# Scores of a slot's two heads issued separately in the first and the last attention round of a decoder-block kernel

**Profiler page.** One profiled execution on the slowest core, in us unless ns is written; L12 is line 12 of the kernel. 1 busy time (PEld: TensorE's weight loads), 2 busy tenths in 40 slices (PEclk: granted clock), 3 DMA queues, 4 the chain that ended last, 5 costly groups with the idle time before them and its releaser, 6 DMA issues. The chain is left out here.

```text
span 1828.8 us, 30943 instructions
## 1 busy us (share of the span) xinstructions
PE 1704.4 (93%) x9410; PEld 886.2 (48%) x9410; DVE 1320.4 (72%) x3721; ACT 830.2 (45%) x2962; POOL 705.8 (39%) x903
## 2 busy tenths in 40 slices
PE   6689999999999999999999999999999988489996
PEld 2354555555555555555555555555555444233332
DVE  2566787878787878787878878787878674565553
ACT  0454645454545454545464646454546451122321
POOL 2344444444443434343434444444434331024342
PEclk9889999999999999999999999999999989689999
DMA  5000101000010101010101010100000405299996
GB/s 203 24 1 12 35 26 36 24 28 31 23 36 23 36 14 45 11 47 11 47 11 47 11 47 11 47 11 36 11 36 12 192 13 230 90 345 373 372 370 201
DMA packets 45220, 145.48 MB, mean 80 GB/s; under 512 B 3632, under 2 KB 3888, under 8 KB 44912
## 3 DMA queue, kind: packets, MB, share of 16 engines
q1 hardware_dynamic: 38000, 127.02, 18.1%
q0 software_dynamic: 7168, 17.83, 4.1%
HBM read 118.08 MB, written 26.76 MB: 79 GB/s over the span
## 5 line engine op out<-in xcount | busy, mean ns | idle before, releaser
L419 POOL TENSOR_SCALAR ex<-ex,rden 128x128 f32<-128x128 f32 (+1 forms) x512 | 403.8, 804 | 528.9 <-DVE cmul L694 528.9
L477 ACT ACTIVATE ex<-psum,low 128x128 f32<-128x128 f32 (+1 forms) x1024 | 417.1, 422 | 398.3 <-DVE low L685 398.2
L939 PE MATMUL psum<-wqkv_sb,xnT 128*128 128x512 f32 x768 | 356.4, 608 | 7.0 <-DVE rope L676 6.2
L685 DVE TENSOR_REDUCE low<-psum 128x2 f32<-128x256 f32 (+1 forms) x512 | 259.5, 549 | 58.2 <-PE psum L972 58.2
L939 PE MATMUL psum<-wo_sb,oT 128*128 128x512 f32 x512 | 226.7, 596 | 3.8 <-DVE oT L830 3.4
L703 DVE SCALAR_TENSOR_TENSOR diff<-ex,cmul 128x128 f32<-128x128 f32 (+1 forms) x512 | 190.8, 434 | 42.7 <-POOL ex L419 42.6
L939 PEld LDWEIGHTS psum<-wqkv_sb,xnT 128*128 128x128 f32 x768 | 140.6, 193 | 161.9 <-issue 161.8
L477 ACT ACTIVATION_READ_ACCUMULATOR ex<-psum,low 128x1 f32 x1024 | 211.7, 207 | 0.0
L398 POOL TENSOR_SCALAR ve<-mv 128x1 f32<-128x1 f32 x96 | 22.0, 229 | 377.4 <-DVE mv L650 377.2
L485 ACT COPY diffT<-psum 128x384 f32<-128x384 f32 x256 | 111.3, 495 | 90.1 <-PE psum L949 88.5
L939 PEld LDWEIGHTS psum<-wo_sb,oT 128*128 128x128 f32 x512 | 95.5, 191 | 113.4 <-issue 109.2
(11 more groups left out here) (170 smaller groups left out, 2412.9 us busy)
## 6 DMA issues: line engine op xcount, KB each, us to landing
w_slot<-wexp SPq DMA_DIRECT2D x32, 1536.0 KB, 16.8
w_slot<-wexp SPq DMA_DIRECT2D x32, 768.0 KB, 18.7
table<-row SPq DMA_DIRECT2D x16, 576.0 KB, 2.8
xt<-x SPq DMA_DIRECT2D x16, 512.0 KB, 3.2
ct<-ctx SPq DMA_DIRECT2D x16, 512.0 KB, 3.2
x<-x SPq DMA_DIRECT2D x16, 512.0 KB, 3.2
out<-x SPq DMA_DIRECT2D x16, 512.0 KB, 2.7
wqkv_sb<-wqkv SPq DMA_DIRECT2D x3, 1024.0 KB, 8.2
```

What stands on the lines that cost most here:

```text
L419: ins = nc.gpsimd.tensor_scalar(ex[:, j % 2, 2 * h, s], ex[:, j % 2, 2 * h, s], rden[:, j % 2, k:k + 1], None, ALU.mult)
L477: ins = nc.scalar.activation(ex[:, j % 2, q, s], psum[:, q, s], ACT.Exp, bias=low[:, j % 2, k:k + 1], scale=-1.0, accum_out=den[:, j % 2, ...
L685: ins = vec.tensor_reduce(low[:, j % 2, at:at + 2], psum[:, 2 * h:2 * h + 2, t * P:P + 2 * t * P], AX.X, ALU.min)
L939: return nc.tensor.matmul(out_, lhsT, rhs, start=start, stop=stop)
```

**Old kernel.**

| | value |
|---|---|
| median of three runs | 1828.99 us (1827.99 to 1829.15) |
| profiled execution | 1830.6 us, span 1828.8 us, mean granted TensorE clock 0.97 |
| busy over the span | PE 93%, PEld 48%, DVE 72%, ACT 45%, POOL 39% |

**Reference program.**

```python
def _forward(x, Wq, Wk, Wv, Wo, lambda_q1, ...):      # x: layernorm of the input
    q = (x @ Wq).reshape(B, T, H, 2 * DH).transpose(0, 2, 1, 3)     # H = 16, DH = 32
    k = (x @ Wk).reshape(B, T, KV, 2 * DH).transpose(0, 2, 1, 3)    # KV = 4
    v = (x @ Wv).reshape(B, T, KV, 2 * DH).transpose(0, 2, 1, 3)
    q1, q2 = rope(q[..., :DH]), rope(q[..., DH:])                   # k1, k2 the same
    s1 = jnp.einsum('bhtd,bhsd->bhts', q1, k1) * scale + mask
    s2 = jnp.einsum('bhtd,bhsd->bhts', q2, k2) * scale + mask
    diff = softmax(s1) - lam * softmax(s2)
    out = jnp.einsum('bhts,bhsd->bhtd', diff, v)
    ...                                                             # norm over heads, out @ Wo
x = x + attn(layernorm(x)); x = x + xattn(layernorm(x), ctx); x = x + moe(layernorm(x))
```

**Modification.** In rounds 0 and 15 (`apart`) `visit(s)` for s of 1 and more makes the scores of head 0 of slot s+1 only, and a new function `second(s)` makes head 1 of slot s+1, after a wait for the exponentials of head 1 of slot s. `second(0)` stands ahead of `visit(1)`, `second(1)` behind the turning of xn and ahead of the output projection. In slots 2 to 6 of these rounds `late(s)` (turning the differences of slot s-1) and `second(s)` move ahead of the q, k, v products that stood before `late`. The other engines' programs and all other rounds stay as they were.

```diff
@@ -1029,11 +1029,22 @@
 
             heads = tab[:, HEADS:HEADS + P]
 
+            apart = rd.key in (0, B - 1)
+
             def visit(s):
-                if s2:
+                if s2 and apart and s:
+                    if s + 1 < UNITS:
+                        pe.wait_ge(head_done[0], r * UNITS + (s + 1))
+                        scores([(s + 1, 0)])
+                elif s2:
                     pe.wait_ge(head_done[0], r * UNITS + (s + 1))
                     alone(pe)
                     scores([(s, 1), (s + 1, 0)] if s + 1 < UNITS else [(s, 1)])
+
+            def second(s):
+                if s2 and apart and s + 1 < UNITS:
+                    pe.wait_ge(head_done[1], r * UNITS + (s + 1))
+                    scores([(s + 1, 1)])
 
             def collect(j):
                 if s2:
@@ -1067,6 +1078,7 @@
                 turn_chunks("rT", row)
             if s3:
                 context_v(0)
+            second(0)
 
             visit(1)
             if s4:
@@ -1077,6 +1089,7 @@
             if s1:
                 pe.wait_ge(normed[0], (r + 2) * TT)
                 turn_chunks("xnT", xn)
+            second(1)
             if s3 and not last:
                 pe.wait_ge(gdone, r)
                 output(0)
@@ -1096,19 +1109,27 @@
             collect(0)
             if s4 and not last:
                 turn_keys()
+            if apart:
+                late(2)
+                second(2)
             if s1:
                 emptied(pe, turns, "xnT0")
                 emptied(pe, turns, "xnT1")
                 qkv(0, 0)
-            late(2)
+            if not apart:
+                late(2)
             if s1:
                 qkv(0, 1)
 
             visit(3)
             collect(1)
+            if apart:
+                late(3)
+                second(3)
             if s1:
                 qkv(0, 2)
-            late(3)
+            if not apart:
+                late(3)
             if s3:
                 pe.wait_ge(normed[1], (r - 1) * (2 * TT) + TT)
                 for n in range(2):
@@ -1118,9 +1139,13 @@
 
             visit(4)
             collect(2)
+            if apart:
+                late(4)
+                second(4)
             if s1:
                 qkv(1, 0)
-            late(4)
+            if not apart:
+                late(4)
             if s3:
                 for name in ("qx0", "qx1"):
                     emptied(pe, sums, name)
@@ -1129,18 +1154,26 @@
 
             visit(5)
             collect(3)
+            if apart:
+                late(5)
+                second(5)
             if s1:
                 qkv(1, 1)
-            late(5)
+            if not apart:
+                late(5)
             if s3:
                 context_scores(2)
                 context_scores(3)
 
             visit(6)
             collect(4)
+            if apart:
+                late(6)
+                second(6)
             if s1:
                 qkv(1, 2)
-            late(6)
+            if not apart:
+                late(6)
 
             visit(7)
             if s3:
```

**After the run.** The kernel now needs 1.9% more time.

The changed kernel takes 1863.01 us (median of four, 1860.03 to 1865.21) against 1829.07 us before: 1.0186 times the time, 95% interval 1.0173 to 1.0198, or +34 us. The forecast direction was right, the size was not: 1844 us was forecast, with 1853 us as the upper bound.

What follows compares the result with a forecast made beforehand. No engine is full in rounds 0 and 15; a loop through TensorE, VectorE and ScalarE sets the pace. Round 0 about +12 us and round 15 about +4 make +16, less one for the clock: 1844 us, range 1833 to 1853.

Steps and rivals of the forecast that it cites:

- Slower: Sign of the whole kernel's change: slower by over 0.2%, at a chance of 0.84.
- the serial loop: Round 0, slots 5 and 6: rope through products run in series, about 9.4 us against 7.2, +2 us each.
- The clock: Whole kernel: 1 us taken off the sum for a denser TensorE seeing less of the low clock.
- Slots 2 and 3: Round 0: slot 2 loses about 4.5 us awaiting a difference, slot 3 another 3.5 as exponentials wait for its v.
- Slot 7 giving back 2 to 3 us: Round 0: slot 7, relieved of its scores, gives 2 to 3 us back.
- More blocks of scores: Rounds 0 and 15: six further blocks, about 1.2 us each with masks, 7 us more TensorE time a round.
- Round 15: Block ahead of the projections waits for head 1's exponentials, +4.7 us with earlier blocks; round about +4 us.
- The other side: Earlier scores let reductions and exponentials run ahead, the loop shortens: 1822 us; faster by over 0.2%: 0.10.

**Why the prediction was wrong in size.**

The main cause of the measured +34 us: in the first attention round (round 0) the q, k, v products of a slot, a slot being two heads' work, were put behind the turned difference, that is the difference of the two softmax maps, which VectorE makes and TensorE transposes. VectorE takes its work in order and must finish rope, the rotary embedding of the previous slot's products, before it makes that difference. TensorE, VectorE and again TensorE then work one after the other, TensorE sits idle 2.0 to 2.5 us in four of the slots 2 to 6, and it is granted its lower clock in much of the rest. Round 0 grew from 75.9 to 100.9 us; the last round added 8.1 us, mostly by a wait put ahead of its output projection. With the products put back ahead of the difference and the score blocks still apart, round 0 took 79.5 us and the kernel 1840.4 us. With four of VectorE's six ropes moved out of the loop and nothing else changed, it took 85.9 us and the kernel 1849.1 us.

- **Slower, and the serial loop: right.** The forecast put 9.4 us on a slot of the loop products, rope, reduction, difference, turning, second block, and +12 us on round 0. In a kernel that was changed in the same way, but in which TensorE filled idle time with 80 repeated matmuls and made all its q, k, v products at the upper clock, slots 5 and 6 took 9.7 us each and round 0 87.4 us, +11.5. So the loop was costed rightly for a TensorE at full speed. That the sum comes so near is in part luck: the figures given for the slots (4.5, 3.5, twice 2, less 2 to 3) add up to about 9.5 and not 12, slot 4 had none and added 2.7 us, and the round of the kernel before, from which both are counted, ran at a granted clock of 0.78, that of the filled kernel at 0.86.
- **The clock: the step that failed.** The forecast took one microsecond off for "a denser TensorE seeing less of the low clock". The reverse came. The loop made TensorE less dense: behind waits of 2.0 to 2.5 us the products of slots 2, 3, 5 and 6 took 8.8 (for two), 6.0, 5.3 and 6.0 us, where 3.7 us is one at 2.4 GHz. The term was -1 us and should have been about +13.5 us for round 0, by which filling the idle time shortened the round in the profiled executions (by the medians of the whole kernel the filling gave back 8.3 us), and about +2.5 us for round 15. The table shows how it builds up: the start of each slot's first scores in round 0, later than before (from the round's start), in us.

| | slot 3 | slot 4 | slot 5 | slot 6 | end |
|---|---|---|---|---|---|
| changed kernel | +7.3 | +14.4 | +16.9 | +21.3 | +25.0 |
| with idle time filled | +4.3 | +8.1 | +10.8 | +13.5 | +11.5 |
| products put back ahead | +2.8 | +2.7 | +5.5 | +6.0 | +3.6 |

- **Slots 2 and 3: right at the full clock.** The forecast said 4.5 us for slot 2 and 3.5 more for slot 3, since both products of slot 2 wait for one difference and ScalarE's exponentials wait for slot 3's v. The kernel with idle time filled shows +4.3 by the start of slot 3, 0.6 of it from slots 0 and 1, and +3.8 in slot 3; the changed kernel +7.3 and +7.1, at the lower clock.
- **Slot 7 giving back 2 to 3 us: missed on both sides.** From the start of slot 7 to the end the kernel with idle time filled gained 4.2 us on the kernel before (+15.7 to +11.5), part of it by the clock (the first turned difference of slot 7 took 0.87 us against 1.54 before); the changed kernel gained only 1.6 (+26.6 to +25.0).
- **More blocks of scores: small, as forecast.** Eight matmuls on two row groups take 0.92 us, sixteen on four 0.94 us, so a split buys a second block at full price. In the Trainium skill, "TensorEngine Tiling (Array Packing)", section "Key Properties", different tiles can run their weight loads and matmuls in parallel; the trace agrees, with 0.92 against 0.94 us. Yet with the products put back ahead, the split lengthened round 0 by only 3.6 us, where 7 us of TensorE time were forecast and 8.5 us of busy time came; the rest found room in waits that TensorE had anyway.
- **Round 15: mechanism right, size half.** The forecast was +4 us, +8.1 came. The block ahead of the projection had to wait 2.55 us for ScalarE, and behind that wait the block took 2.1 instead of 1.2 us and the projection 8.69 instead of 7.10: +7.1 us by slot 2 against the 4.7 forecast, and again the missing part, 2.5 us, is the clock. Slots 2 and 3 added 2.1 us where none was forecast, no more than two executions of the same code of this round can differ by (83.9 and 81.8 us for that of the kernel before, all of it in slots 2 and 3); slots 4 to 7 together gave 1.1 back, where 0.5 was forecast. With the block behind the projection round 15 took 87.1 us, and 85.7 us in a kernel whose round 0 was left as before.
- **The other side.** A gain, to 1822 us, was thought possible if earlier scores let VectorE and ScalarE run ahead. They could not: VectorE takes its work in order, and rope stood ahead of the reduction. With rope moved behind, slots 5 and 6 took 7.6 us instead of 11.3 and 12.9; the kernel before took 6.9 and 7.6 us for them, so even then nothing was won. Nor did earlier scores win anything with the products put back ahead: that kernel was still 0.7% slower than before.

The Trainium skill, "TensorE: Matmul & The Clock Gate", section "A second HAM failure mode: psum-queue depth-cycling", tells of a bf16 kernel whose TensorE idles briefly and often between groups of matmuls, swings between its two clock levels and loses throughput by it. This case's trace agrees for waits on another engine: with 2.0 to 2.5 us of waiting in four slots the granted clock was 0.73 in the round, and 0.86 once 1.3 to 1.9 us of each was filled.

Not settled: why the split and the order cost more together (25.0 us) than apart (3.6 and 12.4). The second block inside the loop and more time at the lower clock are read from the traces; their shares were not measured apart. Each round was also profiled once in each kernel, and the same code differs between executions with the clock granted: 100.9 and 104.3 us for round 0 of the change, 91.1 to 92.9 us for its round 15. So the 13.5 us of the clock are known to a few microseconds only.

**What to carry to other kernels.**

Before work is moved ahead of a product on one engine, follow what the product feeds on the other in-order engines: a consumer that stands ahead of the next producer in its queue closes a loop, and what was overlapped becomes a sum. Then ask what the new waits do to TensorE's clock; here the loop cost round 0 about 11.5 us at the upper clock and 25.0 us as it ran. In this kernel an early start of one stage could pay only where the engine behind it can take the work out of its old order, and the block that waits for another engine did better behind independent work (round 15 took 85.7 and 87.1 us) than ahead of it (92.0 us).

**What the hardware showed that was not expected.**

Eighty redundant matmuls made the kernel 8 us faster than the same kernel without them (1854.8 against 1863.0 us, ratios to the kernel before 1.0147 and 1.0186, intervals not overlapping). In slot 5 of round 0 of the changed kernel a wait of 2.01 us was followed by products of 5.29 us in place of 3.70; in slots 4 and 5 of round 15 of the kernel before, waits of 1.65 us were followed by eight products of the same size at full speed, 3.60 us.

Executions of one kernel also differ with the clock that they are granted. The kernel with the second block of round 15 behind the projection gave 1854.5, 1855.3, 1862.7 and 1862.9 us, with a mean granted clock of 0.965 in the first two and 0.962 in the others; only one of them was profiled (1862.9 us), so what decides which clock comes stays open.
